# A transformer layer on eight cores: first values in the prologue, late large loads, second tokens in another buffer

## What was changed

The two value projections of batch 0 move from units 0 and 3 to the prologue, ahead of the matmuls on zeros, of which 12 of 29 are left. The low half of their weights is made by GpSimd in place of VectorE. Batch 1's tokens go to `x1T`, which is free until batch 0's feed-forward, so their copies need not wait for the last projection of batch 0; they are made at unit 8 in place of 15, and batch 1's values are projected from unit 14 and 20. The projections 4 to 9 and the Gram matrix start 3 to 9 units earlier, and the decoder's bias product stands apart at unit 23. The decoder's weights are loaded early, in place of those of the output and the base, and the loads of the encoder, output and base weights go to the end of the prologue's queue. The copies and low halves of the large weights move from units 0 to 5 to units 16 to 24 (the last two low halves stay at 41 and 27), and the addition of the identity moves on GpSimd behind the turns of projections 3 to 5 and the low half of batch 1's tokens.

```diff
--- before.py
+++ after.py
@@ -83,11 +83,11 @@
 
 
 
-QK_AT = (-4, -3, -2, -1, 3, 6, 22, 34, 42, 53)
-V_AT = ((3, 0), (25, 26))
-GRAM_AT = 16
-
-GRAM_READ, CONSTS_AT = 22, 44
+QK_AT = (-6, -5, -4, -3, 0, 3, 15, 24, 36, 44)
+V_AT = ((-1, -2), (14, 20))
+GRAM_AT, BIAS_AT = 8, 23
+
+GRAM_READ, BIAS_READ, CONSTS_AT = 14, 25, 44
 RESIDUAL_AT = 48
 ADAPTERS_AT = 70
 
@@ -101,15 +101,15 @@
 PIECES = {"qk": 6, "v": 6, "gram": BLOCKS, "encode": 4, "score": 5, "loss": 2, "finish": 2}
 
 
-WEIGHTS_LOW_AT = (24, 41, 27)
-ROPE_AT, WEIGHTS_AT, X_AT = (3, 15, 19), (0, 4, 5), 15
+WEIGHTS_LOW_AT = (16, 24, 41, 27)
+ROPE_AT, WEIGHTS_AT, X_AT = (7, 9), (19, 21, 22, 24), 8
 
 STACK_AT = (22, 33, 39, 50, 58, 67)
 
 QK_READ, ROTATE, HIGH, MIDDLE = PIECES["qk"], PIECES["qk"] + 2, PIECES["qk"] + 7, PIECES["qk"] + 9
 LAST = (B - 1, 1)
 
-PROLOGUE_WARM = (9, 29)
+PROLOGUE_WARM = (9, 12)
 
 
 def ffn_at(b, j):
@@ -128,7 +128,7 @@
 
 STARTS = {("maxima", q): maxima_at(q) for q in range(QUARTERS)}
 STARTS |= {("qk", m): at for m, at in enumerate(QK_AT)}
-STARTS |= {("gram",): GRAM_AT, ("wb",): GRAM_AT + BLOCKS}
+STARTS |= {("gram",): GRAM_AT, ("wb",): BIAS_AT}
 for b in range(B):
     STARTS |= {("v", b, j): V_AT[b][j] for j in range(2)}
     for j in range(2):
@@ -251,6 +251,8 @@
 
         junk = xraw[:, :, 0:HALF]
 
+        tokens_of = (xt, x1T)
+
 
         def raw(w, cols):
             return w.rearrange("p c n -> p (c n)").rearrange("p (k c n) -> p k c n", c=EC, n=cols)
@@ -320,7 +322,7 @@
         zero_st = sem("zero_st")
         xlo_st = [sem(f"xlo_st{b}") for b in range(B)]
         wlo_st = sem("wlo_st")
-        wvolo_st = sem("wvolo_st")
+        wvlo_st = sem("wvlo_st")
         wbase_st = sem("wbase_st")
 
 
@@ -443,22 +445,24 @@
             load_qk(KEY, 1)
             load_raw(sp, 0, wvT)
             sp.dma_start(idn[:, :], ident).then_inc(idn_in, 16)
-            load_raw(sp, 1, woT)
-            load_raw(sp, 2, W_base)
+            load_raw(sp, 4, decT)
+            sp.dma_start(small[:, :], consts).then_inc(const_in, 16)
+            sp.dma_start(cidi[:, :], cidx).then_inc(const_in, 16)
+            sp.dma_start(wups[R + 1:R + 2, :], b_base).then_inc(const_in, 16)
             for m in DVE_ROPE:
                 stack(sp, m, [t for t in ROWS if t not in POOL_ROWS.get(m, ())], stack_in)
 
             for c in range(EC):
                 sp.wait_ge(xlo_st[0], c + 1)
                 load_x(1, c)
-
             sp.wait_ge(one_st, 1)
             sp.dma_start(ks[STACK:STACK + MROWS, :, :, :].rearrange("p b h s -> p (b h) s"),
                          one[:, :].unsqueeze(1).to_broadcast([MROWS, B * H, S])).then_inc(one_in, 16)
-            sp.dma_start(small[:, :], consts).then_inc(const_in, 16)
-            sp.dma_start(cidi[:, :], cidx).then_inc(const_in, 16)
-            sp.dma_start(wups[R + 1:R + 2, :], b_base).then_inc(const_in, 16)
             stack(sp, POOL_ROPE[0], ROWS, stack_in)
+            load_raw(sp, 3, encT)
+            load_raw(sp, 1, woT)
+            load_raw(sp, 2, W_base)
+
             for u in range(END):
                 for q in range(QUARTERS):
                     if u == maxima_at(q) + 1:
@@ -470,7 +474,7 @@
                     adapters()
                 if u == RESIDUAL_AT:
 
-                    sp.wait_ge(wlo_st, len(RAW) - 2)
+                    sp.wait_ge(wlo_st, len(RAW) - 1)
                     was_emptied(sp, ("wb",))
                     sp.dma_start(x1[:, :, :, :].rearrange("p b t e -> p (b t) e"),
                                  x.rearrange("b (t p) e -> p (b t) e", p=P)).then_inc(res_in, 16)
@@ -488,7 +492,7 @@
             def low_x(b):
                 for c in range(EC):
                     pool.wait_ge(xhi_st[b], c + 1)
-                    low(xt[:, LO, c, :], xraw[:, c, :], xt[:, HI, c, :], xlo_st[b])
+                    low(tokens_of[b][:, LO, c, :], xraw[:, c, :], tokens_of[b][:, HI, c, :], xlo_st[b])
 
             def low_weight(k):
                 pool.wait_ge(whi_st, k + 1)
@@ -532,20 +536,21 @@
             for k, (w, whole) in enumerate(((wq, wq_raw), (wk, wk_raw))):
                 pool.wait_ge(wqkhi_st, k + 1)
                 low(w[:, LO, :, tok(1)], whole[:, :, tok(1)], w[:, HI, :, tok(1)], wqklo_st)
-            for m, rows in POOL_ROWS.items():
-                stack(pool, m, rows, pool_stack_in)
-            load_raw(pool, 3, encT)
-            load_raw(pool, 4, decT)
-            add_identity()
+            stack(pool, 0, POOL_ROWS[0], pool_stack_in)
+
+            pool.wait_ge(whi_st, 1)
+            low(wv[:, LO], wv_raw, wv[:, HI], wvlo_st)
+            stack(pool, 1, POOL_ROWS[1], pool_stack_in)
             pool.wait_ge(trig_in, 16 * 2)
             rotate(POOL_ROPE[0])
             low_x(1)
             for m in POOL_ROPE[1:3]:
                 rotate(m)
+            add_identity()
             for u in range(END):
                 for k, at in enumerate(WEIGHTS_LOW_AT):
                     if u == at:
-                        low_weight(k + 2)
+                        low_weight(k + 1)
                 for m in POOL_ROPE[3:]:
                     if u == QK_AT[m] + ROTATE:
                         rotate(m)
@@ -580,12 +585,9 @@
                 copy(oT[:, own, :], ps_o[:, 0:HALF]).then_inc(o_st, 1)
 
             def high_x(b):
-                if b:
-
-                    read_out(act, ("qk", POOL_ROPE[2]))
                 for c in range(EC):
                     act.wait_ge(x_in[b][c], 16)
-                    copy(xt[:, HI, c, :], xraw[:, c, :]).then_inc(xhi_st[b], 1)
+                    copy(tokens_of[b][:, HI, c, :], xraw[:, c, :]).then_inc(xhi_st[b], 1)
 
             def store_v(b, j):
                 ps = read_out(act, ("v", b, j))
@@ -689,13 +691,16 @@
             high_part(0)
             middle_part(0)
             high_weight(0)
-            high_weight(1)
             high_part(1)
             middle_part(1)
             high_part(2)
             for piece in range(3):
                 store_qk(3, piece)
             middle_part(2)
+            for j in (1, 0):
+                store_v(0, j)
+            high_part(3)
+            middle_part(3)
             for u in range(END):
                 if 0 <= u // UNITS - LAG < SLOTS:
                     exp(u // UNITS - LAG, u % UNITS)
@@ -704,24 +709,25 @@
                         store_o(g)
                 for b in range(B):
                     for j in range(2):
-                        if u == V_AT[b][j] + PIECES["v"]:
+                        if b and u == V_AT[b][j] + PIECES["v"]:
                             store_v(b, j)
                 if u == GRAM_READ:
                     store_gram()
+                if u == BIAS_READ:
                     store_wb()
                 if u == X_AT:
                     high_x(1)
-                for m, at in zip(POOL_ROPE, ROPE_AT):
-                    if m in (4, 5) and u == at:
+                for m, at in zip(POOL_ROPE[1:3], ROPE_AT):
+                    if u == at:
                         for piece in range(3):
                             store_qk(m, piece)
-                    if u == at + 3:
+                    if u == at + 7:
                         high_part(m)
-                    if u == at + 5:
+                    if u == at + 9:
                         middle_part(m)
                 for k, at in enumerate(WEIGHTS_AT):
                     if u == at:
-                        high_weight(k + 2)
+                        high_weight(k + 1)
                 for m in POOL_ROPE[3:]:
                     if 0 <= u - QK_AT[m] - QK_READ < 3:
                         store_qk(m, u - QK_AT[m] - QK_READ)
@@ -999,16 +1005,10 @@
             turn(2, 3)
             low_part(1)
             leave(2)
-            for k in range(2):
-                w, whole = RAW[k]
-                dve.wait_ge(whi_st, k + 1)
-                nc.vector.tensor_tensor(w[:, LO], whole, w[:, HI].bitcast(F32),
-                                        ALU.subtract).then_inc(wvolo_st, 1)
+            low_part(2)
             for u in range(END):
                 if u < UNITS * SLOTS:
                     maximum(u // UNITS, u % UNITS)
-                if u == 1:
-                    low_part(2)
                 for q in range(QUARTERS):
                     if u == maxima_at(q):
                         negate(q)
@@ -1147,7 +1147,7 @@
                     if m == 0 and n < 2 * EC:
                         pe.wait_ge((xhi_st, xlo_st)[n // EC][b], n % EC + 1)
                     ins = three(ps[:, 0:hi - lo], lambda i, c: w[:, i, c, tok(chunk)],
-                                lambda k, c: xt[:, k, c, lo:hi], some=(n,))
+                                lambda k, c: tokens_of[b][:, k, c, lo:hi], some=(n,))
                 if piece == pieces(step) - 1:
                     end(ins, step)
 
@@ -1155,13 +1155,13 @@
                 step = ("v", b, j)
                 ps = begin(step, piece)
                 if not (b or piece):
```

(6 more changed lines are left out.)

## The program it belongs to

```python
# attention: x (16, 512, 256), 16 heads of 16
q = rope((x @ w_q.T).reshape(b, s, H, HD), cos, sin)
k = rope((x @ w_k.T).reshape(b, s, H, HD), cos, sin)
v = (x @ w_v.T).reshape(b, s, H, HD)
att = softmax(einsum('bqhd,bkhd->bhqk', q, k) / sqrt(HD))
x = layernorm(x + einsum('bhqk,bkhd->bqhd', att, v).reshape(b, s, H * HD) @ w_o.T)
# feed-forward with a routed adapter
base = x @ W_base + b_base
recon = relu(x @ W_enc[n] + b_enc[n]) @ W_dec[n] + b_dec[n]       # n = 0..7
adp = connected_idx[argmin over n of mean((recon - x) ** 2)]       # one per sequence
y = base + relu(x @ W_down[adp] + b_down[adp]) @ W_up[adp] + b_up[adp]
x = layernorm(x + y)
```

## Baseline

| | |
|---|---|
| device time, median of 3 runs | 224.09 us (223.35 to 224.28) |
| the profiled execution, its own time | 224.05 us |
| its span, slowest core (5) | 222.2 us; the other cores 216.3 to 219.6 us |
| granted TensorE clock, mean by core | 0.950 to 0.981 of full speed |
| TensorE (PE) busy | 199.2 us, 90% |
| VectorE (DVE) busy | 144.4 us, 65% |
| ScalarE (ACT) busy | 121.9 us, 55% |
| GpSimd (POOL) busy | 62.6 us, 28% |
| share of TensorE in the chain that ended last | 64% |

### Profiler output for the unedited kernel

How to read it: one execution, slowest core, us unless ns; L and a number is a source line. 1 busy time by engine, 2 the same in 40 slices (tenths; PEclk the granted TensorE clock), 3 DMA queues, 4 the chain that set the end, 5 groups by cost and what they waited for, 6 DMA issues and landing times.

```text
span 222.2 us, 4252 instructions; the slowest of 8 cores (216.3 to 222.2 us)
## 1 busy us (share of the span) xinstructions
PE 199.2 (90%) x1574; PEld 134.1 (60%) x1574; DVE 144.4 (65%) x327; ACT 121.9 (55%) x261; POOL 62.6 (28%) x76
## 2 busy tenths in 40 slices
PE   7798949999999898998999999899998999999990
PEld 2563743768544344553487755368767656999870
DVE  3587828666687785888873798976483450257345
ACT  2346254346898789685565655857446488303110
POOL 2066625747666673641000000100000110011003
PEclk9999975579999999999999999999999999999996
DMA  4935973020048155059000000000000001000102
GB/s 103 303 95 156 237 158 112 17 55 3 4 120 248 38 142 143 4 152 182 4 0 3 0 3 3 0 4 1 0 3 1 3 0 50 0 0 4 47 0 94
DMA packets 16088, 13.86 MB, mean 62 GB/s; under 512 B 3666, under 2 KB 14867, under 8 KB 16003
## 3 DMA queue, kind: packets, MB, share of 16 engines
q1 hardware_dynamic: 15588, 12.09, 20.3%
q0 software_dynamic: 480, 1.51, 2.5%
HBM read 6.12 MB, written 1.05 MB: 32 GB/s over the span
## 4 chain that ended last, share of the span: by engine, by line
PE 64%; DVE 15%; DMA 7%; ACT 5%; issue 5%; POOL 1%; SPq 1%; DVEq 0%; ACTq 0%
PE work L1058 27%; PE ps_o L1058 13%; PE ps_m L1058 11%; PE ps_s L1058 11%; DVE mx L798 7%; DMA x<-decT 4%; DMA oT<-wkT 3%; ACT pr L569 3%; PE work L1176 1%; DVE x L875 1%; DVE xraw L926 1%; POOL rstd L523 1%; DVE bn L860 1%; ACT turning L562 1%; PE work L1217 1%
## 5 line engine op out<-in xcount | busy, mean ns | idle before, releaser
L798 DVE TENSOR_REDUCE mx<-ps_m 128x1 f32<-128x512 f32 x128 | 85.8, 686 | 38.3 <-PE ps_m L1058 36.9
L569 ACT ACTIVATE pr<-ps_s 128x512 f32<-128x512 f32 x128 | 74.8, 599 | 42.0 <-PE ps_s L1058 40.7
L1058 PE MATMUL ps_m<-ks,qs 96*128 96x512 bf16 x128 | 52.7, 413 | 4.3 <-DVE mx L798 2.5
L1058 PE MATMUL ps_s<-qs,ks 98*128 98x256 bf16 x256 | 49.9, 278 | 3.7 <-ACT pr L569 3.3
L523 POOL TENSOR_TENSOR rstd<-ve,mhalf 128x1 f32<-128x1 f32 x16 | 8.5, 548 | 112.5 <-DVE ve L870 112.5
L1058 PE MATMUL work<-xt,wqkv 128*128 128x512 f32 (+1 forms) x60 | 28.8, 552 | 4.7 <-ACT vs L562 2.9
L1058 PEld LDWEIGHTS ps_s<-qs,ks 98*128 98x128 bf16 x256 | 17.9, 99 | 24.2 <-ACT pr L569 11.7
L1058 PE MATMUL ps_o<-pr,vs 128*17 128x256 f32 x512 | 30.7, 380 | 0.0
L1058 PEld LDWEIGHTS ps_o<-pr,vs 128*17 128x17 f32 x512 | 13.4, 97 | 14.1 <-issue 4.5
L1058 PEld LDWEIGHTS ps_m<-ks,qs 96*128 96x128 bf16 x128 | 12.9, 101 | 14.1 <-DVE mx L798 9.4
L1058 PEld LDWEIGHTS work<-xt,wqkv 128*128 128x128 f32 x60 | 14.2, 254 | 8.3 <-ACT vs L562 3.1
(11 more groups left out here) (134 smaller groups left out, 249.7 us busy)
## 6 DMA issues: line engine op xcount, KB each, us to landing
ks<-parts SPq DMA_DIRECT2D x22, 128.0 KB, 2.4
qs<-parts SPq DMA_DIRECT2D x12, 128.0 KB, 2.3
qs<-parts SPq DMA_DIRECT2D x21, 64.0 KB, 2.0
xraw<-xT SPq DMA_DIRECT2D x4, 256.0 KB, 6.0
x<-x SPq DMA_DIRECT2D x1, 1024.0 KB, 5.7
out<-x SPq DMA_DIRECT2D x4, 256.0 KB, 2.2
turning<-wup SPq DMA_DIRECT2D x1, 520.0 KB
x<-encT POOLq DMA_DIRECT2D x1, 512.0 KB, 7.2
```

Of the source, the lines that this page charges most:

```text
L569: nc.scalar.activation(pr[:, i % PR_RING, k % 2, 2 * (k // 2):2 * (k // 2) + 2, :], ps_s[:, k % 2, :, :], ACT.Exp, scale=float(HD) ** -0.5 ...
L798: nc.vector.tensor_reduce(mx[:, h // HC, k % 2, h % HC:h % HC + 1], ps_m[:, k % 2, :], AX_X, ALU.max).then_inc(mx_st, 1)
L1058: return nc.tensor.matmul(dst, lhsT, rhs, start=first, stop=last, skip_group_check=True)
```

## A guess before measuring

TensorE's order was taken to hold up the first 24 units. Scores 4.6 us earlier, 4 us of values and 1 us of projection 6 promised up to 9.5 us; less three, 224.1 - 6.5 = 217.6 us, range 212.8 to 222.0.

## Timing with the edit

The edit cost 4.5% of the run time.

The changed kernel takes 233.97 us (median of 4 runs, 233.13 to 234.95) against 224.06 us (223.35 to 224.28) for the kernel before: a ratio of 1.0449, with a 95% interval of 1.0400 to 1.0499. It is 9.9 us slower. In the profiled executions the slowest core spans 232.5 us (core 1) against 222.2 us, and the other cores 225.3 to 231.4 us against 216.3 to 219.6 us.

A forecast was written before the change was run, and what follows sets the result against it.

The forecast's parts named there:

- The prologue and the late loads: Before unit 0: 24 values matmuls take 4.8 us, end near 21; unit 0 starts near 23.3, a microsecond late.
- the 2.92 us stall: First 24 units: TensorE idles 2.92 us for the first value projection's store, behind late encoder and decoder weight copies on ScalarE.
- the first scores: At 48.12 us before the change, forecast near 43.5 us, 4.6 us earlier.
- Up to unit 24 TensorE has about 18 us of work, 20 with gaps: Units 0 to 24: at full clock without the stall, maxima pacing units at 0.70 us, first scores near 43.5 us.
- The wait for the identity's addition: Unit 21: ScalarE may wait for this addition, now on GpSimd behind three rotations; no separate size given.
- The rest reaches the end, since TensorE is nearly full from 40 us on: From 40 us on: TensorE busy 19.47 of 20 us, so some 6.5 us of gain reaches the end.
- The clock: Around unit 12: probably still falls where TensorE has maxima alone, as 0.50 from 34 to 40 us before.
- The other side: Units 12 to 30: GpSimd's longer queue, late banks, two 3 us idles, half clock; 226 us; slower side's chance 0.07.

## Afterwards

### Why the prediction was wrong

**The main cause.** Moving the second batch's projections 7, 8 and 9 earlier (from units 34, 42 and 53 to 24, 36 and 44, so by up to ten units and not nine) costs 9.2 of the 9.9 us: with only those three put back at units 34, 42 and 53 the kernel took 224.76 us (ratio 1.0039), with 6 and 7 early 229.69 us (1.0241), and with all three 233.97 us (1.0449). The rest is a balance: the prologue's part gained 2.7 us, the second batch's early values with the decoder's bias took back 2.4, and projection 6's early place about 1 (by ratios of 0.9881, 0.9990 and 1.0039). Each engine runs its program in a fixed order. ScalarE, standing at a part of a projection that GpSimd or the DMA queue has not delivered, also holds back the exponentials and the bank stores behind it, and TensorE runs dry within two units (ScalarE stood from 64.90 us, TensorE from 66.06 us). Then TensorE's clock falls to half, and the same work costs nearly double: 32 products with the values took 3.62 us behind the wait at unit 37 and 1.92 us without it.

For projection 7 a run shows this. ScalarE waits at unit 37 for two things that end within a microsecond of one another: the stacking of projection 5, kept at its old unit 33 behind the maxima's rows, and GpSimd's rotary turn of projection 7, behind the low halves of two weights. With the first alone made early, in the changed kernel, the wait stayed (2.34 us of ScalarE, 234.43 us in all). With both made early, in the kernel with 6 and 7 early, the 16 units from 32 to 48 fell from 20.54 to 15.65 us, below the 16.50 us of the kernel before. The total fell by only 1.4 us (228.50 us, ratio 1.0179 for 1.0241): in the median core 3.2 of the 5.5 us that projection 7 had cost came back, and on the slowest core a new wait of 3.52 us, for the rows of maxima that are stacked under the queries, took its place. That run also moved VectorE's small constants, and the low halves alone were never moved in this kernel, so it shows what both ends of the wait cost together. For projections 8 and 9, 4.3 us, the trace shows ScalarE full from 85 to 90 us with copies of projection 9, a part of projection 8 and exponentials, and TensorE's clock at 0.50 from 90 to 95 us. That cause is read from the trace; no run took it apart, and no run says how much of the loss the clock alone makes.

**The prologue and the late loads: right.** I said that values in place of warming matmuls would cost a microsecond at unit 0 and remove the 2.92 us stall. The 24 matmuls took 3.38 us and not 4.8, unit 0 came at 22.59 us and not 23.3, the stall was gone, and this part alone, with all of the second batch's work at its old places, gave 221.06 us (ratio 0.9881). Its size was overstated, because I read the slowest core alone. I forecast the first scores at 43.5 us, 4.6 us earlier than that core's 48.12. With the prologue's part alone they came at 43.84 us on the slowest core and 43.1 in the median of the eight, but that median had been 45.0 us before: a gain of 1.9 us. The forecast time was met in part by luck, as its sum had the full clock up to unit 24 and the clock in that run was 0.50 from 35 us on. Of the 1.9 us that this kernel was ahead at unit 16, 0.9 were left at unit 32.

**"Up to unit 24 TensorE has about 18 us of work, 20 with gaps": the step that failed.** The first scores came at 49.45 us and not at 43.5, later than before (48.12 us; in the medians of the eight cores 49.0 for 45.0). I had counted TensorE's matmuls and VectorE's pace and not the chain behind each projection: ScalarE's copies, three operations on GpSimd, a copy, a GpSimd operation, a copy, another one, and the stacking. The chain itself did not get longer: projection 5's ended on GpSimd at 41.7 us, and at 42.3 us with the second batch's work at its old places. What was new is that steps moved early stood behind it. The store of the values at unit 20 stood on ScalarE behind two copies of that chain and made TensorE wait 2.87 us. The median of the first scores was 43.1 us with the prologue's part alone, 46.4 with the second batch's values early (and the decoder's bias at unit 23), and 49.2 with projection 6 early as well. With projections 6 to 9 late in both, the kernel took 221.06 us without the early values and 224.35 us with them, a step of 3.3 us by these medians and 2.4 by the ratios; projection 6's delay of the scores was mostly made up by unit 48. The wait for the identity's addition, which I did name, was 0.52 us of ScalarE.

**"The rest reaches the end, since TensorE is nearly full from 40 us on": failed.** I took a full TensorE as a sign that work moved ahead is time gained. From unit 32 to 64 the changed kernel has less to project than before and takes 6.9 us longer (40.1 against 33.2 us, medians). The copies and turns of the moved projections on ScalarE and GpSimd were a term that my sum had at nothing, and at the old places, eight to twelve units apart, they cost TensorE no wait of over 1.6 us.

**The clock: seen too small.** I said that it would fall around unit 12. It fell at 34 us, at about unit 15, with no wait of over 0.9 us ahead of it since unit 0, and again at 41, 68 and 89 us, within or just behind the waits. In all it was 0.66 from 40 to 60 us (0.82 before) and 0.83 from 60 to 100 us, where the kernel before had the full clock. The Trainium skill, "TensorE: Matmul & The Clock Gate", section "HAM oscillation — how this bites in real kernels", describes a loop whose waits throttle the clock again each time so that the work behind every wait starts slowly. The trace agrees: the 2.94 us of idle that end at 69 us are followed by 6 us at 0.50, and in the kernel in which that wait was cut to 1.04 us the clock there was 1.00.

**The other side.** The strongest way to a slower kernel that I named was this one: a longer queue on GpSimd, late banks, two waits of 3 us and half clock. I gave it 226 us and the slower side a chance of 0.07. What happened was of this kind but larger, 9.9 us slower and not 2, since I put no collision behind unit 30, and units 32 to 64 alone lost 6.9 us.

### What to carry to other kernels

In a pipeline with places fixed by hand, a step that is moved takes its whole chain along on every engine. List for each engine what stands ahead of the new place and when it can end, and move the places of its feeders too (here projection 5's stacking, left at unit 33 while projection 7, which needed its buffer, moved to 24). When one wait is taken away and the time stays, look for a second condition of the same instruction, take both away, and judge by the time between fixed markers as well as by the total, since the slowest core can hide a stretch that has been mended. Work is not worth more for being done earlier: here three projections cost 9.2 us more in a bunch at units 24, 36 and 44 than spread over 34, 42 and 53, in idle time and then in clock.

### What the hardware showed that I had not expected

VectorE prepares small constants in four operations of at most 16 columns. They took 0.15 us each where GpSimd was idle (at 75.74 us of core 3, in the kernel where they had been moved to unit 48). In a kernel where they met GpSimd's low halves and turns, at 72 us, the first took 0.23 us and the other three 2.40, 1.29 and 1.29 us, each ending within 0.03 us of a GpSimd operation's end:

```profile
72.06 2.36 POOL L490 TENSOR_TENSOR wdec<-x,wdec 128x1024 fp32r<-128x1024 f32 x1
74.37 1.27 POOL L515 TENSOR_TENSOR turning<-turning,trig 128x512 f32<-128x512 f32 x1
75.60 1.26 POOL L516 TENSOR_TENSOR turning<-turning,trig 128x512 f32<-128x512 f32 x1
```

The Trainium skill, "SBUF — State Buffer", section "SBUF: two separate sides", says that VectorE and GpSimd share a pair of ports as an exclusive lock, held for a whole instruction, and that a VectorE operation needs it in a two-port mode, or with two SBUF inputs against a GpSimd operation that reads SBUF. The trace agrees: an operation of 16 columns with two SBUF inputs lasted as long as GpSimd's of 1024, while the maxima, which read PSUM, kept their 0.69 us.

Two rows of 4 KB were issued from 0.6 us behind a load of 1 MB, on the same queue, and on one core TensorE waited 3.52 us for them; in the same execution it waited 0.3 to 1.8 us on four others, and not at all on the remaining three. The load landed 9.3 us after its issue on the core that waited longest and 7.3 us after it on core 1, which did not wait. Beside this order and these times no run shows what the rows waited for.
